# Four chained cross-attention layers on one core: key and query stacks in long runs, one copy of the text from memory, later bulk loads, and products of zeros in slots 4 and 5

### What is the reference?

```python
# layer 0 (B=4, S=256, C=160, H=20, Dh=8, E=256)
q, k_t, v_t = heads(x @ W_q), heads(text_ehs @ W_k), heads(text_ehs @ W_v)
probs_t = softmax(einsum('bhsd,bhtd->bhst', q, k_t) * Dh ** -0.5)
text_out = einsum('bhst,bhtd->bhsd', probs_t, v_t)
qsem = l2norm(einsum('bhst,bte->bhse', probs_t, text_ehs))      # context sum of each head
sem = einsum('bhse,bne->bhsn', qsem, l2norm(ip_ehs))
probs_ip = softmax(q @ k_ip * Dh ** -0.5 + 0.5 * sem) * spatial_mask
x = (text_out + probs_ip @ v_ip) @ W_out + b_out + x
# layer 1: sem from one softmax over all channels, added to the scores of each head
text_probs = softmax(einsum('bqc,bkc->bqk', q, k_text) * scale)
sem = einsum('bqc,bnc->bqn', text_probs @ text, ip) * scale
ip_probs = softmax(q_h @ ip_k_h * scale + 0.5 * sem) * spatial_mask
# layers 2 and 3: text and image (and object, other) segments with plain softmaxes
```

### What was edited?

- Memory for keys and queries is laid out by half first, so that a row of a stack is one run of 10 x 256 bf16 (5 KB) in place of ten runs of 512 bytes; the two stores with several copies are split by half, so five stores for each projection in place of three.
- The text of a batch is loaded once (it was loaded four times, once for each place of the ring), and GpSimd copies it to the three other places (`copy_text`).
- ScalarE issues the constants, `wv0`, the context and `x` of batches 2 and 3, and the first text after the first query stack has landed.
- The image values' products (`VIP`, `VW`), the key projection of slot 3 and the query projection of slot 2 have new places.
- In slots 4 and 5, TensorE does two bf16 products of zeros of 512 columns at every second step (`keep_streaming`), into bank 4.

```diff
+STORES = 5
 PLACES = {
-    "before": dict(K=[1], Q=[5], NORM=[7], VIP=[7]),
-    "first": dict(K=[2], VW=[6, 10], VIP=[8], V=[11], M=[4, 13], Q=[18]),
+    "before": dict(K=[1], Q=[], NORM=[7]),
+    "first": dict(K=[12], VW=[8, 14], VIP=[6, 10], V=[11], M=[4, 13], Q=[2, 18]),
...
-        k_dram = nc.dram_tensor("k_dram", [SLOTS, NPROD, HALF * 2 * T], BF16).ap()
-        q_dram = nc.dram_tensor("q_dram", [SLOTS, NPROD, HALF * 2 * S], BF16).ap()
+        k_dram = nc.dram_tensor("k_dram", [SLOTS, 2, NPROD, HALF * T], BF16).ap()
+        q_dram = nc.dram_tensor("q_dram", [SLOTS, 2, NPROD, HALF * S], BF16).ap()
...
+        def load_text(eng, b):
+            for c, rows in enumerate((P, P - NIP0)):
+                eng.dma_start(text[0:rows, b % 2, 0, c, 0:E], t["text"][0:rows, KT * b + c])\
+                    .then_inc(loaded_text[b % 2], 16)
...
-            def load_text(b):
-                for c, rows in enumerate((P, P - NIP0)):
-                    src = t["text"][0:rows, KT * b + c].unsqueeze(1).broadcast_to([rows, RING, E])
-                    sp.dma_start(text[0:rows, b % 2, :, c, 0:E], src).then_inc(loaded_text[b % 2], 16)
...
-                if s == FIRST + 2:
-                    sp.wait_ge(text_zeroed, 1)
-                    load_text(0)
...
-                    dst = dram[COPIES[key[0]][part]].rearrange("a (p x) -> p a x", p=HALF)
-                    src = split[:, part].rearrange("p h t -> p (h t)").unsqueeze(1)
-                    sp.dma_start(dst, src.broadcast_to([HALF, NPARTS - part, 2 * T])).then_inc(done, 16)
+                    rows = COPIES[key[0]][part]
+                    if part == NPARTS - 1:
+                        sp.dma_start(dram[:, rows.start].rearrange("h (p t) -> p h t", p=HALF), split[:, part])\
+                            .then_inc(done, 16)
+                        return
+                    for half in range(2):
+                        dst = dram[half, rows].rearrange("a (p t) -> p a t", p=HALF)
+                        src = split[:, part, half].unsqueeze(1).broadcast_to([HALF, NPARTS - part, T])
+                        sp.dma_start(dst, src).then_inc(done, 16)
...
             def stack(dst, src, done):
                 for half in range(2):
-                    rows = src.rearrange("a (d s h t) -> h (a d) s t", d=D, s=NS, h=2)[half]
-                    sp.dma_start(dst[64 * half:64 * half + ROWS], rows).then_inc(done, 16)
+                    rows = src[half].rearrange("a (d x) -> (a d) x", d=D)
+                    sp.dma_start(dst[64 * half:64 * half + ROWS].rearrange("r s t -> r (s t)"), rows).then_inc(done, 16)
...
+            def keep_streaming(s, h):
+                quads = (s - B) * QUADS + h // 4 - 1
+                if quads > 0:
+                    pe.wait_ge(outT_ready, quads)
+                else:
+                    text_left(pe, B * H * QT)
+                for _ in range(2):
+                    mm(bank[4][:], zeros[:, 0:P], zeros[:], start=True, stop=True)
...
                     if h % 2 == 0 or units:
                         score_pair(s, h, exp and h % 2 == 0, units)
+                    if B <= s < B + 2 and u in (0, 2):
+                        keep_streaming(s, h)
...
-                if s == -2:
-                    for name, dst in (("segmask", segmask), ("ident", ident), ("identb", identb),
-                                      ("spatial", spatial), ("bo", bo), ("ipmask", ipmask)):
-                        act.dma_start(dst[:], t[name]).then_inc(loaded_const, 16)
-                    act.dma_start(wv[0][:], t["wv0"]).then_inc(loaded_w[0], 16)
...
                     if (s, h) == (-2, 5):
-                        for b in range(2, B):
-                            load_ctx(act, b)
-                            load_x(act, b)
+                        act.wait_ge(q_loaded[0], 32)
+                        for name, dst in (("segmask", segmask), ("ident", ident), ("identb", identb),
+                                          ("spatial", spatial), ("bo", bo), ("ipmask", ipmask)):
+                            act.dma_start(dst[:], t[name]).then_inc(loaded_const, 16)
+                        act.dma_start(wv[0][:], t["wv0"]).then_inc(loaded_w[0], 16)
+                        load_ctx(act, 2)
+                        load_x(act, 2)
+                        act.wait_ge(text_zeroed, 1)
+                        load_text(act, 0)
+                        load_ctx(act, 3)
+                        load_x(act, 3)
...
+            def copy_text(b):
+                pool.wait_ge(loaded_text[b % 2], 32 * (b // 2 + 1))
+                ring = text[:, b % 2, :, :, 0:E]
+                for r in range(1, RING):
+                    ins = nc.gpsimd.tensor_copy(ring[:, r], ring[:, 0])
+                ins.then_inc(text_copied, 1)
...
+                    if (s, h) == (-1, 8):
+                        copy_text(0)
+                    if 0 <= s < B - 1 and h == H - 1:
+                        copy_text(s + 1)
```

More of the change, by code:

```diff
@@ L214, in hops @@
         keys["K"] = [("K", ahead)]
-        keys["Q"] = [("Q", ahead)]
+        keys["Q"] = [("Q", x) for x in {-1: [], 0: [2, 3]}.get(s, [ahead])]
     if next2 is not None and layer(next2) == 1:
@@ L227, in hops @@
         keys["NORM"] = [("NORM", 0)]
-        keys["VIP"] = [("VIP", 0)]
     if s == 0:
         keys["VW"] = [("VW", 0), ("VW", 1)]
-        keys["VIP"] = [("VIP", 1)]
+        keys["VIP"] = [("VIP", 0), ("VIP", 1)]
     if following is not None:
@@ L371, in program @@
         ident = sb("ident", [P, P])
+        zeros = sb("zeros", [P, 512], BF16)
         identb = sb("identb", [P, P], BF16)
@@ L432, in program @@
         text_zeroed = sem("text_zeroed")
+        text_copied = sem("text_copied")
         vals_placed = sem("vals_placed")
@@ L599, in both_to_stack @@
                         store_part(("Q", k), qsplit, q_dram[k], q_stored, part)
-                sp.wait_ge(k_stored, 48 * (k + 1))
+                sp.wait_ge(k_stored, 16 * STORES * (k + 1))
                 stack(kstack[:, batch(k)], k_dram[k], k_loaded[batch(k)])
-                sp.wait_ge(q_stored, 48 * (k + 1))
+                sp.wait_ge(q_stored, 16 * STORES * (k + 1))
                 stack(qstack[:, batch(k)], q_dram[k], q_loaded[batch(k)])
@@ L650, in _ @@
                 if s == 0:
+                    queries_to_stack(2)
                     maxima_to_stack(0, 1)
@@ L659, in _ @@
                         sp.wait_ge(y_full, s * H * QT)
-                    load_text(s + 1)
+                    load_text(sp, s + 1)
                 if 0 < s + 1 < SLOTS:
@@ L667, in _ @@
                     sp.dma_start(t["out"][:, :, b * S:(b + 1) * S], xT[:, :, b * S:(b + 1) * S]).then_inc(out_stored, 16)
-                if -1 <= s and s + 3 < SLOTS:
+                if 0 <= s and s + 3 < SLOTS:
                     queries_to_stack(s + 3)
@@ L772, in text_product @@
                 if h == 0:
-                    pe.wait_ge(loaded_text[batch(s) % 2], 32 * (batch(s) // 2 + 1))
+                    pe.wait_ge(text_copied, s + 1)
                 if n == 0:
@@ L1074, in hop @@
                     if s:
-                        act.wait_ge(stored, 48 * s)
+                        act.wait_ge(stored, 16 * STORES * s)
                     if l == 1:
@@ L1521, in link @@
                 pool.wait_ge(pool_step, steps[0])
+            nc.gpsimd.memset(zeros[:], 0.0)
             nc.gpsimd.memset(ones[:], 1.0).then_inc(ones_ready, 1)
```

### What did one profiled run look like?

One profiled execution on the slowest core, in us unless ns is written; L12 is line 12 of the kernel. 1 busy time (PEld: TensorE's weight loads), 2 busy tenths in 40 slices (PEclk: granted clock), 3 DMA queues, 4 the chain that ended last, 5 costly groups with the idle time before them and its releaser, 6 DMA issues.

```text
span 660.1 us, 12322 instructions
## 1 busy us (share of the span) xinstructions
PE 564.5 (86%) x4116; PEld 374.3 (57%) x4116; DVE 390.2 (59%) x1588; ACT 385.7 (58%) x963; POOL 153.8 (23%) x259
## 2 busy tenths in 40 slices
PE   7276999989999989997977878888898899898885
PEld 4144776667667766765534445455555565564552
DVE  1355555454355445435766899987877877767121
ACT  2114555665567557656655777786656756556561
POOL 6101001100110011013235475751411211202021
PEclk9555899989999999999577899899989999999997
DMA  4967410530261022003105032523523514300000
GB/s 140 229 119 170 107 47 22 126 89 7 57 175 36 8 68 56 8 15 74 36 20 107 11 93 52 106 64 74 127 69 73 131 48 97 75 27 1 26 11 10
DMA packets 61057, 46.43 MB, mean 70 GB/s; under 512 B 4265, under 2 KB 59369, under 8 KB 60997
## 3 DMA queue, kind: packets, MB, share of 16 engines
q1 hardware_dynamic: 58469, 43.62, 28.4%
q10 hardware_dynamic: 2528, 2.04, 1.1%
HBM read 28.03 MB, written 17.61 MB: 69 GB/s over the span
## 4 chain that ended last, share of the span: by engine, by line
PE 62%; DVE 19%; ACT 9%; issue 5%; DMA 3%; POOL 2%; SPq 0%; DVEq 0%; POOLq 0%; ACTq 0%
PE bank L787 21%; PE bank L763 8%; PE bank L795 8%; DVE negmax L1245 7%; PE bank L720 5%; PE bank L816 5%; PE bank L849 4%; PE bank L704 4%; ACT probs L1020 4%; DVE bank L1272 2%; DVE rest L1382 2%; DMA qstack<-q_dram 2%; DVE bank L1260 2%; PE bank L891 1%; ACT qsplit L1000 1%
## 5 line engine op out<-in xcount | busy, mean ns | idle before, releaser
L1245 DVE TENSOR_REDUCE negmax<-bank 128x2 f32<-128x154 f32 (+5 forms) x640 | 202.2, 368 | 26.3 <-PE bank L704 26.0
L1020 ACT ACTIVATE probs<-bank 128x512 f32<-128x512 f32 x280 | 153.8, 596 | 55.6 <-PE bank L720 37.5
L787 PE MATMUL bank<-early_late,probs 128*128 128x269 f32 x640 | 168.6, 406 | 9.8 <-DVE parts_out L1283 9.1
L787 PEld LDWEIGHTS bank<-early_late,probs 128*128 128x128 f32 x640 | 117.3, 193 | 45.5 <-DVE parts_out L1283 17.8
L1053 ACT ACTIVATE bank<-bank 128x256 f32<-128x256 f32 x160 | 59.3, 371 | 72.9 <-PE bank L787 72.2
L720 PE MATMUL bank<-qstack,kstack 54*128 54x256 bf16 (+1 forms) x640 | 65.2, 282 | 35.9 <-ACT probs L1020 14.3
L704 PE MATMUL bank<-kstack,qstack 48*128 48x256 bf16 x640 | 67.2, 287 | 16.4 <-DMA qstack<-q_dram 10.4
L720 PEld LDWEIGHTS bank<-qstack,kstack 54*128 54x128 bf16 (+1 forms) x640 | 20.1, 95 | 87.3 <-ACT probs L1020 44.2
L1565 POOL TENSOR_TENSOR steered<-steered,semk 128x512 f32<-128x512 f32 x40 | 51.4, 1288 | 56.8 <-ACT steered L1000 56.8
L1283 DVE COPY parts_out<-bank 128x13 f32<-128x13 f32 x160 | 24.3, 166 | 68.2 <-ACT bank L1053 67.6
L1543 POOL TENSOR_TENSOR early_late<-vals_wide,colscale 128x26 f32<-128x26 f32 x80 | 17.1, 237 | 203.7 <-PE bank L787 202.8
(11 more groups left out here) (117 smaller groups left out, 684.1 us busy)
## 6 DMA issues: line engine op xcount, KB each, us to landing
kstack<-k_dram SPq DMA_DIRECT2D x32, 240.0 KB
qstack<-q_dram SPq DMA_DIRECT2D x32, 240.0 KB, 4.8
k_dram<-ksplit SPq DMA_DIRECT2D x16, 240.0 KB, 3.6
q_dram<-qsplit SPq DMA_DIRECT2D x16, 240.0 KB, 2.4
k_dram<-ksplit SPq DMA_DIRECT2D x16, 160.0 KB, 2.7
q_dram<-qsplit SPq DMA_DIRECT2D x16, 160.0 KB, 2.0
early_late<-in_text SPq DMA_DIRECT2D x4, 512.0 KB
early_late<-in_text SPq DMA_DIRECT2D x4, 496.0 KB
```

Of the source, the lines that this page charges most:

```text
L787: ins = mm(out[:, 0:E + COLS], probs[:, n % 8, c, qt * P:(qt + 1) * P], text[:, batch(s) % 2, n % RING, c, 0:E + COLS], start=(c == 0), st ...
L1020: nc.scalar.activation(probs[:, n % 8].rearrange("p c q -> p (c q)"), source, ACT.Exp, scale=SCALE).then_inc(probs_ready, 1)
L1245: return nc.vector.tensor_reduce(dst[:, :, g:z], src[:, :, lo:hi].rearrange("p s (g k) -> p s g k", g=z - g), AX.X, ALU.max, negate=True)
```

### What were the times without the change?

| | before |
|---|---|
| device time, median of 3 | 656.1 us (654.88 to 657.16) |
| profiled execution, own time | 661.92 us |
| its span, first to last instruction | 660.1 us |
| TensorE (PE) busy | 564.5 us, 86% |
| VectorE (DVE) busy | 390.2 us, 59% |
| ScalarE (ACT) busy | 385.7 us, 58% |
| GpSimd (POOL) busy | 153.8 us, 23% |
| granted TensorE clock, mean | 0.917 |
| moved by DMA | 46.43 MB in 61,057 packets |
| chain that ended last, by engine | PE 62%, DVE 19%, ACT 9%, issue 5%, DMA 3%, POOL 2% |

### What was predicted before the run?

It took TensorE's wait for the first stack to bound the start, and half-clock TensorE slots 4 and 5, with VectorE bounding at full clock. Sum: 656.1 - 7 (start) - 3 (zeros) - 1 (later stacks) = 645 us, range 635 to 655.

### What happened to the run time?

The kernel now needs 0.81% more time.

| | before | after |
|---|---|---|
| device time, median of 6 runs each | 657.33 us (654.88 to 660.34) | 662.70 us (660.34 to 663.69) |
| ratio to before | | 1.0081, 95% interval 1.0041 to 1.0121 |
| profiled execution, own time | 661.92 us | 662.39 us |
| its span | 660.1 us | 660.8 us |
| moved by DMA | 46.43 MB, 61,057 packets | 43.36 MB, 46,770 packets |

The changed kernel is slower by 0.8%, some 5 us.

The account below looks back on a forecast made before the run.

Parts of the forecast that it names:

- loads that arrive late: Start: held loads may arrive late for the first value projection, giving 1 us back.
- gain of 4.5 us at the stack: Start: 5 KB runs and held loads take 4.5 us off the 7.93 us copy of q_dram into qstack.
- the later stacks: After the start: shorter stack loads later in the kernel give 1 us.
- half given back: Before the first text product: some 6.8 us of half-clock projections move to full clock; about half, 3.4 us, comes back.
- the text stage keeps its length: Text stage after the start: TensorE's own work, same length; GpSimd's text copies fit in idle time.
- 3 us net: Slots 4 and 5: 40 products of zeros cost 8.6 us, half in idle time; clock holds partly, 3 us net gain.
- The rival named in the prediction: Slots 4 and 5 stay at half clock, zeros cost 17 us, late loads halve start's gain: some 664 us; slower 0.07.
- the start's 7: Start: stack and moved projections, less late loads, give some 7 us.

Follow-up runs that it names:

- second trace of before: The kernel before, unchanged, traced once more because the first trace's execution lay about 5 us above the median; own time 658.82 us.

### Why was the prediction wrong?

The forecast was 645 us, faster; the kernel takes 662.7 us and is slower by 0.8%.

**Main cause: the bulk loads held behind the first query stack came too late for the work right behind it.** The loads are constants, the first value weights `wv0`, and later context, `x` and text. With these loads alone put back to where they were before (early loads), the kernel took 658.7 us, ratio to before 1.0009 (0.9975 to 1.0043), against 662.7 us. With the old places of the projections kept, late loads took 661.0 us and early loads 657.6 us. The forecast counted 1 us for loads that arrive late, beside a gain of 4.5 us at the stack; held loads cost 3.4 to 4.0 us net by the medians, what they gain at the stack included. Each of the two pairs by itself is near the noise (runs from 655.4 to 661.6 us against 660.3 to 663.7 us, and from 656.4 to 664.7 us against 659.7 to 664.2 us); both go the same way, and the traces show the wait. ScalarE waits until the stack has landed at 23.35 us and then issues six constants of 1 to 64 KB ahead of `wv0`, at some 0.45 us each:

```profile
23.37 0.37 ACTq L1210 DMA_DIRECT2D segmask<-in_segmask  x1
...
26.20 0.45 ACTq L1211 DMA_DIRECT2D wv<-in_wv  x1
```

So `wv0` is issued at 26.20 us and, among the loads and stores of the next two slots, lands after 5.49 us. With early loads it was issued at 16.46 us and landed after 5.7 us, ahead of the stack. The first value projection begins at 31.74 us; with early loads it began at 28.59 us. Holding the loads brought the stack only from 24.73 to 23.35 us, so the stack came 1.4 us sooner and the work behind it 3.2 us later.

**The stack's earlier landing was taken as time off the path: only partly so.** The forecast took 4.5 us off for it; long runs and held loads together gave 3.1 us (26.43 to 23.35 us), and the value projection behind it, which needs another load, took the path over. Another 1 us was forecast for the later stacks. With long runs and the single load of the text alone, the kernel took 658.5 us, ratio 0.9999 (0.9964 to 1.0034): 3 MB less traffic and query stacks that land in 4.1 us in place of 4.8 (medians over all slots, changed kernel and before) are worth nothing measurable. The Trainium skill's page "DMA: Bandwidth & Descriptors" (Specifications) gives 512 bytes as the smallest transfer at line rate, so by it runs longer than the 512 bytes of before win no bandwidth. The stacks did land 0.7 us sooner, with less other traffic beside them, so no run here shows the rule by itself.

**The moved projections were counted as half given back: with early loads they came out at no gain.** The forecast was that work leaving the half-clock stretch costs half as much in the text stage, 3.4 us of gain, and that the text stage keeps its length. By the medians with early loads, the new places took 658.7 us and the old ones 657.6 us. In those traces, by the start of the exponentials, the new places lead the old ones by 4.6 us at head 10 of slot 0 (79.18 against 83.78 us) and trail by 1.0 us at slot 1 (114.67 against 113.66 us): 5.6 us given back within ten heads, and the two traces with late loads give the same 5.6 us. TensorE has hardly any idle time there (in the kernel before it was busy 38.96 of the 40 us from 80 us on), and order adds to the price. The key projection (2.35 us) now stands right behind the last part of a value projection, on the only bank that such work has in slots 0 to 3, and the split of its result holds up VectorE's copies of the text results. TensorE's waits from 85 to 100 us in the changed kernel, where the old places with early loads have one wait of 0.5 us from 80 to 113 us:

```profile
PE bank L832 <- ACT vals_wide L1019: 1.3, 1, 1.3
PE bank L865 <- DVE vbT L1395: 0.6, 1, 0.6
PE bank L803 <- DVE parts_out L1305: 0.5, 1, 0.5
```

The query projection of slot 2 was overlooked: it moved too, to step 2 of slot 0, which is still at half clock (two halves of 1.93 us in the changed kernel). And taking projections out of the stretch let the wait ahead of the image keys' norms grow from 2.2 to 4.2 us (4.0 us with early loads): TensorE got there sooner and waited for four small VectorE instructions, which took 1.7 us from first to last in place of 0.4 us, because GpSimd worked beside them (last section).

**The products of zeros were right in the changed kernel, in kind and nearly in size.** Forecast 3 us net; without them the changed kernel took 666.5 us, 3.8 us more, ratio 1.0146 against 1.0081. Their price had been read off a group of four score products, 0.43 us each at half clock and some 0.22 at full; a pair took 0.97 and 0.54 us, so each cost 0.48 and 0.27 us. The clock from 312 to 349 us is 0.86 with them and 0.55 without. The rival named in the prediction put a clock that stays at half, so that the zeros cost 17 us, beside late loads that eat half of the start's gain, and said some 664 us. The first half didn't happen; the second did, and went further. That 664 us is close to the measured time is luck: the rival's own terms (656.1, less half of the start's 7, less 1 for the later stacks, and 17 more) make 668.6 us. The gain is not the same everywhere: on top of long runs alone they gave 657.6 against 658.5 us, within the noise, and that kernel's trace without zeros found full clock for a part of slot 4 by itself (0.82 from 330 to 349 us).

**Added up by the medians,** one part at a time: before 657.3 us; with long runs and the single load of the text 658.5 us; with the products of zeros as well 657.6 us; with the late loads as well 661.0 us; with the new places as well 662.7 us. The kernel before itself had medians from 657.0 to 658.6 us in three sets of runs, so steps of 1 us are within the noise. Of the 17.7 us between the forecast and the time, some 7 us lie in the held loads and the first stack (forecast 3.5 us of gain, measured 3.4 us of loss) and some 5 us in the moved projections (forecast 3.4 us of gain, measured 1.7 us of loss); the rest is spread over the zeros, the later stacks and the median of before itself, which was 656.1 us in the three runs that the forecast started from.

**What stays open.** How much would come back if `wv0` were issued ahead of the six constants, for no run did that. Whether the new places cost or gain under late loads (662.7 against 661.0 us, intervals that overlap); and the 3.6 us by which the changed kernel's trace trails the second trace of before at slot 15, where the two traces of before differ by 3.4 us.

### What carries over to other kernels?

Before a load is held back to clear the way for another, list the first reader of each held load and the time it needs, small constants issued ahead of it included: the reader behind the freed one becomes the path. Work moved out of a slow stretch into one where its engine is saturated is paid in full there, with the waits of its new neighbours; compare both ends of the stretch, not only the start. Products of zeros can pay where the clock falls to half, and only a run with and without them tells how much. A trace is one execution: take a second one of the same kernel before a difference of some us between two traces is put down to a change.

### What did the runs show of the hardware?

GpSimd slowed small VectorE instructions. In the changed kernel, the copies of image keys (L1490) and their squares (L1491) stand on the wait ahead of the norms; three of the four took 0.57 to 0.64 us, against 0.16 us each in the kernel before. VectorE and then GpSimd, in the changed kernel from 48 us on (start, duration, engine, line, operation):

```profile
48.83 0.57 DVE L1490 COPY ip_keys<-ctxT 128x16 f32<-128x16 f32 x1
49.32 0.64 DVE L1491 TENSOR_TENSOR ipsq<-ctxT 128x16 f32<-128x16 f32 x1
49.88 0.58 DVE L1490 COPY ip_keys<-ctxT 128x16 f32<-128x16 f32 x1
50.38 0.16 DVE L1491 TENSOR_TENSOR ipsq<-ctxT 128x16 f32<-128x16 f32 x1
```

```profile
48.18 1.15 POOL L1583 TENSOR_TENSOR ksplit<-rest,ksplit 80x512 bf16<-80x512 f32 x1 [26.07 <-ACT ksplit L1018]
49.27 1.74 POOL L1575 COPY early_late<-early_late 128x512 f32<-128x512 f32 x3
```

The first ends at 49.40 us, just after GpSimd's subtraction (49.33), and the next two some 0.1 us or less after the first and second of its three copies of the text (some 0.6 us each). The fourth began just ahead of the third copy (50.375 against 50.381 us) and took 0.16 us. With early loads and the same places it is the same; with the old places the copies run later, and each of the four takes 0.16 us. VectorE's reductions from PSUM beside the subtraction kept their length. The Trainium skill's page "SBUF — State Buffer" (Who interferes with whom) says that VectorE copies in the two-port mode, and instructions with two SBUF inputs, contend with a GpSimd instruction for a shared pair of ports, and that whoever issues first holds it for the whole instruction; the trace agrees, the fourth instruction included.

Each of six constants of 1 to 64 KB held ScalarE's queue for 0.37 to 0.47 us to be issued, and together they put off the seventh load by 2.8 us (23.37 to 26.20 us).

The time of one and the same kernel went with its granted clock: of 25 runs of the kernel before, the fastest took 653.99 us at a mean clock of 0.937, the slowest 664.67 us at 0.906.
